# Attention scores in two fp32r parts, two heads on two 64-row tiles of TensorE

**Trace summary.** How to read it: one execution, slowest core, us unless ns; L and a number is a source line. 1 busy time by engine, 2 the same in 40 slices (tenths; PEclk the granted TensorE clock), 3 DMA queues, 4 the chain that set the end, 5 groups by cost and what they waited for, 6 DMA issues and landing times.

```text
span 2153.9 us, 43322 instructions
## 1 busy us (share of the span) xinstructions
PE 2040.9 (95%) x12352; PEld 871.0 (40%) x12352; DVE 1701.4 (79%) x2536; ACT 1422.3 (66%) x2730; POOL 387.7 (18%) x843
## 2 busy tenths in 40 slices
PE   6769999999999999999899999998999999979997
PEld 5623333333333333333233333332333333358886
DVE  6878888888778888887688888886888888867774
ACT  4527777777667777777577777775777777744443
POOL 6641111111010101010101010101010101023443
PEclk9969999999989999999899999998999999989999
DMA  5531010010100101010101010101010101000000
GB/s 175 154 88 22 10 23 12 20 18 14 21 13 1 31 1 31 2 31 2 32 1 31 1 31 2 31 1 32 1 31 2 31 1 31 1 1 20 19 19 20
DMA packets 33556, 54.23 MB, mean 25 GB/s; under 512 B 6714, under 2 KB 29626, under 8 KB 30266
## 3 DMA queue, kind: packets, MB, share of 16 engines
q1 hardware_dynamic: 28922, 48.00, 9.0%
q10 hardware_dynamic: 4416, 3.55, 0.5%
HBM read 34.48 MB, written 16.78 MB: 24 GB/s over the span
## 4 chain that ended last, share of the span: by engine, by line
PE 87%; issue 5%; DVE 3%; POOL 2%; ACT 2%; DMA 1%; SPq 0%; POOLq 0%; DVEq 0%; ACTq 0%
PE ps L845 27%; PE ps L883 25%; PE ps L809 21%; PE ps L935 4%; PE ps L953 4%; PE ps L826 3%; PE ps L812 1%; PE ps L921 1%; ACT prob L676 1%; POOL prob L503 1%; POOL xT_lo L496 1%; DVE mx L1077 1%; PE ps L819 1%; DMA qk_parts<-prob 1%; PE ps L908 1%
## 5 line engine op out<-in xcount | busy, mean ns | idle before, releaser
L1077 DVE TENSOR_REDUCE mx<-ps 128x1 f32<-128x1024 f32 (+7 forms) x1306 | 1296.2, 1030 | 288.0 <-PE ps L809 237.9
L676 ACT ACTIVATE prob<-ps 128x512 f32<-128x512 f32 (+3 forms) x2304 | 1184.4, 560 | 432.2 <-PE ps L883 419.0
L883 PE MATMUL ps<-qs,ks 98*128 98x512 bf16 (+3 forms) x2304 | 716.6, 368 | 17.1 <-issue 9.0
L809 PE MATMUL ps<-ks,qs 96*128 96x512 bf16 (+3 forms) x2348 | 634.2, 369 | 16.1 <-ACT prob L624 8.5
L845 PE MATMUL ps<-prob,vh 128*32 128x512 f32 (+3 forms) x4608 | 615.1, 577 | 18.9 <-POOL prob L550 18.2
L883 PEld LDWEIGHTS ps<-qs,ks 98*128 98x128 bf16 x2304 | 186.3, 97 | 653.9 <-ACT prob L676 577.3
L550 POOL TENSOR_SCALAR_AFFINE_SELECT prob<-prob 128x128 f32<-128x128 f32 x512 | 146.8, 294 | 1019.5 <-ACT prob L676 980.5
L809 PEld LDWEIGHTS ps<-ks,qs 96*128 96x128 bf16 x2348 | 224.7, 99 | 224.4 <-DVE mx L1077 29.1
L845 PEld LDWEIGHTS ps<-prob,vh 128*32 128x32 f32 x4608 | 90.9, 108 | 174.7 <-issue 119.7
L536 POOL TENSOR_TENSOR attn_sb<-osum,rden 128x64 f32 x128 | 37.6, 294 | 530.4 <-DVE rden L1106 530.4
L663 ACT ACTIVATE acc_s<-ps 128x512 f32<-128x512 f32 x128 | 76.4, 597 | 75.3 <-PE ps L845 75.3
(11 more groups left out here) (96 smaller groups left out, 1304.6 us busy)
## 6 DMA issues: line engine op xcount, KB each, us to landing
qk_parts<-prob SPq DMA_DIRECT2D x32, 384.0 KB, 2.6
ks<-qk_parts SPq DMA_DIRECT2D x96, 128.0 KB
qs<-qk_parts SPq DMA_DIRECT2D x16, 384.0 KB
qs<-shift SPq DMA_DIRECT2D x264, 1.0 KB
x_sb<-in_L_attn_x SPq DMA_DIRECT2D x8, 512.0 KB, 4.2
qs<-qk_parts SPq DMA_DIRECT2D x16, 256.0 KB
out_dram<-y SPq DMA_DIRECT2D x8, 512.0 KB, 3.0
attn_sb<-in_L_ffn_W ACTq DMA_DIRECT2D x2, 1024.0 KB, 6.4
```

The lines of the kernel that those rows point to most:

```text
L676: nc.scalar.activation(prob[:, (4 * st + k) % RING, col:CH], bank(EXP_BANK + (4 * st + k) % EXP_BANKS)[:, col:CH], ACT.Exp).then_inc(exp_d ...
L809: last = mm(dst[:, 0:cols], qs[hb % 2][0:PAIRS, i * P:(i + 1) * P], ks[hb % 2][0:PAIRS, u * CH:u * CH + cols], start=True, stop=not diag)
L883: mm(bank(EXP_BANK + (4 * st + k) % EXP_BANKS)[:, col:CH], ks[hb % 2][0:AUG, j * P:(j + 1) * P], qs[hb % 2][0:AUG, c * CH + col:(c + 1) * ...
L1077: v.tensor_reduce(mx[:, c % 2, i % TC, us[0] // 2:us[0] // 2 + 1], ps[:, at:at + 2, :].rearrange("p a n -> p (a n)")[:, 0:sum(max_cols(i, ...
```

**Old kernel.**

- time, median of 2 runs: 2158.28 us (2156.34 to 2160.21)
- profiled execution, span: 2153.9 us
- TensorE (PE) busy: 2040.9 us, 95%
- VectorE (DVE) busy: 1701.4 us, 79%
- ScalarE (ACT) busy: 1422.3 us, 66%
- GpSimd (POOL) busy: 387.7 us, 18%
- chain of waits, by line: value products L845 27%, exp scores L883 25%, maximum scores L809 21%
- moved by DMA: 54.23 MB, mean 25 GB/s

**Reference program.**

```python
x = x + layernorm(attention(layernorm(x)))
x = x + layernorm(relu(layernorm(x) @ W1 + b1) @ W2 + b2)      # W1 256x1024, W2 1024x256

def attention(x):                      # 16 heads of 16, 4096 rows, causal
    q, k, v = x @ Wq + bq, x @ Wk + bk, x @ Wv + bv            # each split into heads
    scores = q @ k.T / 4               # per head 4096x4096, -1e5 above the diagonal
    return (softmax(scores) @ v) merged @ Wo + bo
```

**Patch.** q and k are kept as two fp32r parts. Three products of parts take 48 rows for one head, 50 with the two rows of the maximum; two heads lie one above the other, at rows 0 and 64. The unit of work is a pair of heads and 512 queries. In each step of 128 keys the order on TensorE is: exp scores of head 0, maximum scores of head 1, exp scores of head 1, maximum scores of head 0. The ring for maxima has two slots of two banks, one bank per head, and VectorE reads both banks with one instruction; exp scores have three banks. Value products take two key tiles of two heads as the four column tiles, in halves of 256 columns, and leave out the half that is masked wholly. All steps are written out, without a loop. The maxima are split in two parts by GpSimd and copied from PSUM by ScalarE, where VectorE did both. The mask of the diagonal for maxima is now two products with 64 rows. x is loaded for the projections into two small buffers, and a second time for the residual. q's scale goes into its weights.

```diff
-    PARTS = 3
-    PAIRS = 6 * HD
-    AUG = PAIRS + 2
+    PARTS = 2
+    PROD = 3 * HD
+    AUG = PROD + 2
+    HALF_P = P // 2
+    STEPS = [(u, j) for u, (p, c) in enumerate(UNITS) for j in range(TC * (c + 1))]
+    ENTRIES = [(u, t, b) for u, (p, c) in enumerate(UNITS) for t in range(TC) for b in range(c + 1)]
+    QUADS = [(u, jq) for u, (p, c) in enumerate(UNITS) for jq in range(2 * (c + 1))]
+    QUADS_IN_RING = 3
+    RING_SLOTS = 2
+    EXP_BANKS = 3
+    EXP_BANK = 2 * RING_SLOTS
...
-            ks = [sb(f"ks{b}", [AUG, S], bf16, life=attention) for b in range(2)]
-            qs = [sb(f"qs{b}", [AUG, S], bf16, life=attention) for b in range(2)]
+                ks.append(sb(f"ks{b}", [P, S], fp32r, attention))
+                qs.append(sb(f"qs{b}", [P, S], fp32r, attention))
...
+            def score_exp(s, h):
+                u, j = STEPS[s]
+                p, c = UNITS[u]
+                n, col = exp_slot[s] + h, exp_col(c, j)
...
+                if n >= EXP_BANKS:
+                    pe.wait_ge(score_read, n - EXP_BANKS + 1)
+                row = h * HALF_P
+                mm(bank(EXP_BANK + n % EXP_BANKS)[:, col:CH], ks[p % 2][row:row + AUG, j * P:(j + 1) * P],
+                   qs[p % 2][row:row + AUG, c * CH + col:(c + 1) * CH], start=True, stop=True).then_inc(scores_filled, 1)
...
+            def score_max(e, h):
...
+                last = mm(max_bank(e, h)[:, 0:cols], qs[p % 2][row:row + PROD, i * P:(i + 1) * P],
+                          ks[p % 2][row:row + PROD, b * CH:b * CH + cols], start=True, stop=(b < c))
+                if b < c:
+                    last.then_inc(ring_filled, 1)
+                else:
+                    hide_future(e, h)
...
+            def free_entry(e):
...
+                if entry_slot[e] >= RING_SLOTS:
+                    pe.wait_ge(ring_read, entry_slot[e] - RING_SLOTS + 1)
...
+            def values(q, half):
...
+                last_step = 2 * q + 1
+                pe.wait_ge(score_read, exp_slot[last_step] + 2)
...
+                for h in range(2):
+                    for k in range(2):
+                        group = 32 * (2 * h + k)
+                        first, end = value_cols(c, jq, k, half)
+                        last = mm(bank(ACC_BANK)[group:group + HD + 1, first:end], vh[:, 2 * jq + k, 2 * p + h, :],
+                                  prob[:, q % QUADS_IN_RING, h, k, first:end], start=(jq == 0 and half == 0),
+                                  stop=(jq == 2 * c + 1))
...
+            for s in range(-PROLOGUE, NS + TAIL):
...
+                for half in halves(q) if 0 <= q < NQ else ():
+                    if values_step(q) == s:
+                        values(q, half)
+                es = list(entries_at[s])
+                scored = 0 <= s < NS
+                if scored:
+                    score_exp(s, 0)
+                if es:
+                    free_entry(es[0])
+                    score_max(es[0], 1)
+                if scored:
+                    score_exp(s, 1)
+                if es:
+                    score_max(es[0], 0)
...
+            def row_max(e):
...
+                v.tensor_reduce(mx[:, u % 2, :, t, b], ps[:, at:at + 2, 0:cols], axis=AX.X,
+                                op=ALU.max).then_inc(ring_read, 1)
...
+            for s in range(-PROLOGUE, NS + TAIL):
+                if s in copy_at:
+                    copy_acc(copy_at[s])
+                if 0 <= s < NS:
+                    if s % 2 == 0 and s // 2 >= QUADS_IN_RING:
+                        q = s // 2 - QUADS_IN_RING
+                        act.wait_ge(pv_done, product_of[q, halves(q)[-1]])
+                    exponentials(s, 0)
+                    exponentials(s, 1)
```

More of the change, by code:

```diff
@@ L1 @@
+import math
 import concourse.bass as bass
@@ new lines, in sandwich_block_kernel @@
+    AUG = PROD + 2
+    HALF_P = P // 2
+    HALF = CH // 2
+    NP = H // 2
+    UNITS = [(p, c) for p in range(NP) for c in (range(C) if p % 2 == 0 else range(C - 1, -1, -1))]
+    NU = len(UNITS)
+    STEPS = [(u, j) for u, (p, c) in enumerate(UNITS) for j in range(TC * (c + 1))]
+    ENTRIES = [(u, t, b) for u, (p, c) in enumerate(UNITS) for t in range(TC) for b in range(c + 1)]
+    QUADS = [(u, jq) for u, (p, c) in enumerate(UNITS) for jq in range(2 * (c + 1))]
+    NS, NQ = len(STEPS), len(QUADS)
@@ L55, in sandwich_block_kernel @@
     QUADS_IN_RING = 3
[L56 to L59, removed]
+    RING_SLOTS = 2
+    EXP_BANKS = 3
+    EXP_BANK = 2 * RING_SLOTS
+    ACC_BANK = EXP_BANK + EXP_BANKS
     H_BANKS = 2
[L61 to L177, removed]
@@ L181, in sandwich_block_kernel @@
[L181 to L191, removed]
+    STACK_DMAS = 8
@@ new lines, in sandwich_block_kernel @@
+    step_of = {}
+    for s, (u, j) in enumerate(STEPS):
+        step_of.setdefault(u, s)
+    last_entry = {u: e for e, (u, t, b) in enumerate(ENTRIES)}
+    last_quad = {u: q for q, (u, jq) in enumerate(QUADS)}
+    BEHIND = 2
+    SHIFT_STEPS = 8
+    due = {step_of[u] - SHIFT_STEPS: last_entry[u] + 1 for u in range(NU)}
+    PROLOGUE = 20
+    TAIL = 2 * BEHIND + 8
+    entries_at, entered = {}, 0.0
+    for s in range(-PROLOGUE, NS + TAIL):
+        rate = 1.0
+        if s >= 0:
+            rate = max([1.0 if u_first < NS - TC * (C + 1) * C // 2 else 0.0 for u_first in (s,)] +
+                       [(n - entered) / (d - s + 1) for d, n in due.items() if d >= s and n > entered])
+        first = math.ceil(entered - 1e-9)
+        entered = min(float(NS), entered + rate)
+        entries_at[s] = range(first, math.ceil(entered - 1e-9))
@@ new lines, in sandwich_block_kernel, with values_step @@
+    assert entered == NS
+    step_of_entry = {e: s for s, es in entries_at.items() for e in es}
+    assert all(step_of_entry[last_entry[u]] <= step_of[u] - SHIFT_STEPS + 1 for u in range(2, NU))
+    split_at = {step_of_entry[last_entry[u]] + 2: u for u in range(NU)}
+    shift_at = {step_of_entry[last_entry[u]] + 4: u for u in range(NU)}
+    assert len(split_at) == len(shift_at) == NU
+    def values_step(q):
+        return 2 * (q + BEHIND)
+    copy_at = {values_step(last_quad[u]) + 1: u for u in range(NU)}
@@ new lines, in sandwich_block_kernel @@
+    sums_at = {values_step(last_quad[u]) + 3: u for u in range(NU)}
+    assert len(copy_at) == len(sums_at) == NU
+    entry_slot, sums_slot, ring_fills = {}, {}, []
+    exp_slot, shift_slot, score_slots = {}, {}, 0
+    for s in range(-PROLOGUE, NS + TAIL):
+        for e in entries_at[s]:
+            entry_slot[e] = len(ring_fills)
+            ring_fills.append((ring_fills[-1] if ring_fills else 0) + 2)
+        if s in sums_at:
+            sums_slot[sums_at[s]] = len(ring_fills)
+            ring_fills.append(ring_fills[-1] + 1)
+        if 0 <= s < NS:
+            exp_slot[s] = score_slots
+            score_slots += 2
+        if s in shift_at:
+            shift_slot[shift_at[s]] = score_slots
+            score_slots += 1
@@ new lines, in exp_col, with max_cols, value_cols, halves @@
+    def exp_col(c, j):
+        return max(0, j - TC * c) * P
+    def max_cols(c, t, b):
+        return CH if b < c else (t + 1) * P
+    def value_cols(c, jq, k, half):
+        first = 0 if c == 0 and jq == 0 else exp_col(c, 2 * jq + k)
+        return max(first, half * HALF), (half + 1) * HALF
+    def halves(q):
+        u, jq = QUADS[q]
+        return [1] if jq == 2 * UNITS[u][1] + 1 else [0, 1]
+    product_of, products = {}, 0
+    for q in range(NQ):
+        for half in halves(q):
+            products += 1
+            product_of[q, half] = products
@@ L193, in sandwich_block_kernel @@
+    diagonals = {}
+    for s, (u, j) in enumerate(STEPS):
+        if j >= TC * UNITS[u][1]:
+            diagonals[s] = len(diagonals) + 1
     ctx = ExitStack()
@@ L202, in sandwich_block_kernel @@
         identf = sb("identf", [P, P])
-        identb = sb("identb", [P, P], bf16)
-        causal_neg = sb("causal_neg", [P, P], bf16)
+        ident_rows = sb("ident_rows", [P, 2, P], bf16)
+        future_rows = sb("future_rows", [P, 2, P], bf16)
         eps_t = sb("eps_t", [P, 1])
@@ L216, in sandwich_block_kernel @@
         rstd = sb("rstd", [P, TC])
[L217 to L222, removed]
+        mx = sb("mx", [P, 2, 2, TC, C])
+        negm = sb("negm", [P, 2, 2 * TC])
+        negm_hi = sb("negm_hi", [P, 2, 2 * TC], fp32r)
+        negm_lo = sb("negm_lo", [P, 2, 2 * TC])
+        negm_parts = sb("negm_parts", [P, 2, 4 * TC])
+        shift = sb("shift", [4 * TC, 2, P], fp32r)
+        osum = sb("osum", [P, 2, 2 * TC, HD + 1])
+        rden = sb("rden", [P, 2, 2 * TC])
         attn_sb = sb("attn_sb", [P, T, D])
         wqkv = attn_sb[:, 0:3 * KD, :].rearrange("p (w k) n -> p w k n", w=3)
-        WT = [3 * KD + n for n in (0, KD, KD + KD * F // D, KD + KD * F // D + KF)]
+        WT = [T - n for n in (KD + KD * F // D + KF, KD * F // D + KF, KF, 0)]
```

(191 more changed lines are left out.)

375 lines of the change are left out of this document (117 added, 258 removed).

**After the run.** Change in run time: +1.8%.

The kernel with the change takes 2196.18 us (2191.51 to 2200.85), before 2158.28 us: a ratio of 1.0185, 95% interval 1.0117 to 1.0253, from two runs of each. It is slower, by 1.2 to 2.5%, where 1790 us were forecast.

The account below looks back on a forecast made before the run. The prediction took TensorE to bound the kernel between 125 and 1900 us, with VectorE and ScalarE close behind. It summed 120 before the attention + 25 maxima alone + 1390 attention + 254 end = 1790 us, range 1710 to 1930.

Parts of the forecast that it names:

- TensorE bounds the attention: Between 125 and 1900 us of the kernel before: TensorE busy 1727 of 1775 us, so only its work can be shortened.
- two fp32r products on two 64-row tiles run at the same time: Score products in the attention: overlap assumed for rows as for columns, about 0.25 us for each pair.
- the stated way to a slower kernel: Score products of two row halves don't overlap: about 2000 us, or 2400 with own weight loads; chance of slower 0.07.
- the other terms, 399 us: Outside the attention's main term: 120 us before it, 25 for steps running maxima alone, 254 at the end.
- the term of 1390 us for the attention: Attention's 1152 steps: about 1240 us of work on each engine, plus a tenth to an eighth for waits.
- 1240 us of work on each of three equal engines: Attention: TensorE, VectorE and ScalarE become equal, about 1240 us each, with turns, sums and copies.
- waits between three equal engines, with two ring slots: Attention: flat addition for engines waiting on each other, estimated at a tenth to an eighth.
- 0.53 us a step and "a little": Value products on TensorE, each attention step: half a value quad, 0.53 us, plus a little for the 256-column halves.
- the ring of two slots: Ring in the attention, named with the waits between three equal engines, estimated at a tenth to an eighth.
- 145 us to the first exponential: Start of the kernel: about 120 us before the attention and about 25 us for 20 steps running maxima alone.
- 1.05 to 1.1: TensorE's us per attention step: two pairs of score products and half a value quad with its cut.
- the 0.25 taken for it from bf16 products in a row: Pair of score products on TensorE: about 0.25 us, from neighbouring 512-column bf16 products, four in 1.03 us.

**Why the prediction was wrong.**

The main cause of the outcome is how the new kernel hands work from one engine to the next. Two edits that move instructions and remove none brought it from 2196 to 1940 us, 10% faster than before. Issuing the loads of the next heads one every eight steps alone gave 133 us: DMA waits with their fall of the clock. Issuing the two halves of the value products in two successive steps alone gave 102 us: a loop between TensorE and ScalarE. Both together gave 256, which is 21 more than the sum. So of the 406 us between forecast and measurement, 256 were handing over. The other 150 are mostly TensorE's own work, which the forecast put too low.

That TensorE bounds the attention before was right: it was busy 1703 of 1741 us there. That two fp32r products on two 64-row tiles run at the same time was assumed, and was right too; it carried the forecast. With three of four products put on one tile a step took 2.56 us in place of 2.14, both at half clock. That is 0.42 us more, and the product that lost its partner started 0.43 us later. At full clock four products took 0.67 us, less than four turns of the 0.23 us that fp32r products of 512 columns take one after the other. So the stated way to a slower kernel, products that don't overlap (about 2000 us, or 2400 if each also waits for its weights), is not what happened. Its sums were low too: 1152 steps of 1.45 or 1.85 us with the other terms, 399 us, are 2070 and 2530 us.

The step that failed is the term of 1390 us for the attention: 1240 us of work on each of three equal engines, and a tenth to an eighth more for "waits between three equal engines, with two ring slots". The stretch of the exponentials took 1739 us. With both edits it took 1528 us: 211 of the missing 349 us were waits, 138 were left. The forecast counted each engine's work and set a flat addition for the rest. Where the time went:

- The loop. Both halves of a value quad (the value products of two key tiles of two heads) stood in one place, 0.99 us in which no exp score is computed. Behind them ScalarE waits for the first new exp score and its handoff, 0.60 us; its exponential frees a bank after 0.52, the handoff back takes 0.13, and the last pair of scores ahead of the next burst 0.43. With three banks this round of two steps closes at 2.67 us, in which ScalarE has only four exponentials, 2.06 us, and TensorE, issued without the burst, 2.44. The round before took 2.89 us. With the halves in two steps the kernel took 2094 in place of 2196 us. The prediction had priced the value products right, 0.53 us a step and "a little" (0.50 measured in one burst, 0.55 in two), and never asked what the next engine lives on meanwhile. Nor was the ring of two slots the tight place that it named: in the list of waits TensorE's maximum products stand 13 us for VectorE and its exp scores 81 us for ScalarE, and ScalarE itself was idle 630 us until an exp score came.
- The DMA waits. The prediction had no term for them. The rows of the maximum went out behind 3 MB of stack in the same queue: six waits, 66 us, with half clock after each (granted mean 0.94 in that stretch, 0.98 with the loads issued one every eight steps). With the loads spread alone the stretch took 1648 in place of 1739 us and the kernel 2063 us. The Trainium skill, DMA: Bandwidth & Descriptors, section "Two DMAs through the same engine are not ordered", says that descriptors of one queue of an engine start in order. The trace agrees, as the waits went when the large loads were no longer ahead. The DMA engines as a whole had room meanwhile, with a busy share of 0.13; whether the queue's order held the rows or single DMA engines that were full was not told apart, as the rows were never sent by another queue.
- The start. Forecast were 145 us to the first exponential (120 and 25), 196 were measured, for the first rows of the maximum stood behind the second pair's stack, which nobody needs until 422 us. With the loads spread it was 148 us. So the terms of the start were right in sum and the wait missing. The start is 42 us later than before, which turned a tie into a loss, as the exponentials took what they had taken before.
- The size of a step. The three engines weren't equal: with both edits TensorE was busy 1479 of 1528 us, VectorE 1310 and ScalarE 1205, where each was to have 1240. TensorE back to back takes 1.22 us a step, where 1.05 to 1.1 was summed: a pair of score products costs 0.33 to 0.34 us where it follows or precedes another kind, against the 0.25 taken for it from bf16 products in a row. (Even those start 0.21 to 0.22 us apart; the 1.03 us of four has the full length of the last one in it.) That is about 0.15 us in each of 1152 steps, 170 us at most, and with it and 266 instead of 254 us at the end, the kernel with both edits lands at 1940 and not at 1790. Why such a pair costs 0.1 us more than its columns was not tried; the weight loads of the second pair of a step start 0.11 us after those of the first and last 0.19 us, and whether they are hidden was not tested.

The Trainium skill, TensorEngine Tiling (Array Packing), section "Theoretical Speedup", gives up to twice the rate for a contraction of at most 64 rows. By the 0.23 us between the second and the third pair of the kernel after (0.115 us a product, where one after the other they take 0.23), that is reached; in the steady step, 0.17 us a product, it is not.

**What to carry to other kernels.**

When a change brings three engines close to each other, follow one round and not only each engine's work: from the burst on one engine through the first result behind it, the neighbour's work that frees a buffer, and both handoffs, back to the next burst. If that is longer than the work of the fullest engine in the round (here 2.67 us against 2.44), split the burst; more buffers may do it too, but that was not tried here. Look at what stands ahead of each small, urgent DMA in its own queue, above all right after a large prefetch that nobody needs soon, and issue the prefetch in pieces. A wait of 7 to 15 us on TensorE costs more than itself: the clock was at half for 17 to 31 us around each here. And a gain can hide behind another wait: with the value halves alone apart, the DMA waits grew from 66 to 85 us.

**What the runs showed of the hardware that was not expected.**

TensorE stayed at half clock for 3 ms while busy nearly without a gap. In the kernel with the maximum products of both heads on one 64-row tile the granted clock fell at 101.5 us, in a pause of TensorE of 30 us ahead of the attention, and was 0.50 until 3126 us, though TensorE was busy 2970 of the 2975 us from 125 us on. The same kernel with the products two to two on the tiles falls in the same pause, at 103 us, and is back at full clock 89 us later; it has the same instructions and columns, and differs only in the row tile of the operands. Two executions of the slow kernel agree (3387 and 3383 us), and the kernel from before the change, run beside it, took its usual 2154 us at a mean granted clock of 0.98. Busy time is not what the clock goes by alone; what it goes by was not tried.

Products on different row tiles need not start in program order. With exp score of head 0, maximum of head 0, exp score of head 1, maximum of head 1 in the program (head 0 on the first row tile, head 1 on the second), both exp scores start at 1007.71 us and both maximum scores at 1008.05. The Trainium skill, TensorE: Matmul & The Clock Gate, section "The mechanism", says that matmuls keep program order in start and end. Here the measurement says otherwise for starts on different row tiles, and it decides.
